# ViT block on one core: Relu of the feed-forward in its PSUM bank, the square by ScalarE from there, and a new order of steps

## The chip, the cores and the metric
One NeuronCore of one Trainium2 chip runs the whole computation as one program. The metric is device microseconds from start to end of one execution, as a median of several. Six actors matter: TensorE (PE, matmuls and transposes), VectorE (DVE), ScalarE (ACT), GpSimd (POOL), SyncE (SP, which only issues DMAs here) and the DMA engines. Each engine works off its own queue in order. They meet only at semaphores.

## The reference
64 images of 3x224x224 go through patch embedding, one attention block and one feed-forward block that ends in spiking neurons:

```python
h = patches(x) @ W.T + b                   # 196 patches of 768 values -> 256
h = concat([cls_tok, h])                   # 197 tokens
h = h + attention(layernorm(h)) @ Wo.T     # 16 heads of 16, silu(q), silu(k), silu(v), causal softmax
y = square(relu(layernorm(h) @ W_fc.T)) @ W_proj.T     # 256 -> 1024 -> 256
for _ in range(5):                         # spiking neuron
    reset = mem > 1; mem = 0.9 * mem + y - reset; spikes += mem > 1
h = h + spikes / 5
```

The change touches `square(relu(...))` alone.

## The kernel before
Two images are one pair: 394 token columns, features on the 128 partitions. 32 pairs go through a software pipeline. Every kind of work is a *step*, with an index: `ffn1_mm[3]` is the fourth of eight blocks of 128 hidden features, `st[17]` the transposed scores of head slot 17 (32 slots of image and head in a pair), and so on. `STEPS_AT` (line 98) gives each step a place, in units of which 32 make one period. `order()` (line 187) sorts all steps by their place modulo 32; the whole part is how many pairs the step lags behind or runs ahead. `run()` (line 375) walks this one list once for each period, and each engine takes its own steps from it. So the list *is* the order of each queue. The places are not used for anything else but the assignment of banks.

PSUM is eight banks in four families: D has three (embedding, projections, turns, feed-forward), S two (scores), T two (transposed scores), O one. `USES` (line 199) names for each use the step that opens a bank and the step that gives it back; `bank_uses()` (line 218) hands out the bank that comes free first by the places. `wait_full`, `wait_freed` and `wait_free` (lines 365 to 373) wait for the bank's matmuls, for its release, and for the release of the use before.

The steps that the text speaks of:
- *Layer norm 1*: `turn1_mm` (PE, L451) turns tokens to partitions, `turn1_out` (ACT, L652) copies them out, `stats1` (DVE, L814, L818) takes mean and variance, `rstd1` (POOL, L957 to L964) finds 1/sqrt by Newton steps, `apply1` (ACT, L658, four of them) normalizes, `back1_mm` (PE, L473, two) turns back, `back1_out` (ACT, L663) and `back1_rest` (DVE, L901) split into upper and lower part, and `qk_mm` (PE, L485 to L487) begins. `turn2`, `rstd2`, `back2` do the same ahead of the feed-forward.
- *Heads*: `score` (PE, L530, L532) and `smax` (DVE, L853, L857) find row maxima; `max_mm`, `max1`, `max2`, `max3` turn them and `max_rows` (SP, L418) sends them beside the queries by DMA; `st` (PE, L551 to L555) makes transposed scores in a T bank, `exp` (ACT, L747) writes the exponential to SBUF as f16, `p1` (ACT, L750) writes it again into the bank, `p2` (DVE, L868) takes the difference and frees the bank; `pv` (PE, L571 to L577) multiplies with V. `o` (DVE, L877, L880) adds and inverts, `o_div` (POOL, L1008) divides.
- *Output projection*: `ot_mm` (PE, L585), `ot_out` (ACT, L755), `wo_mm` (PE, L597). `g_mm` (PE, L519) spreads the norms of q and k, `q_hat` (DVE, L839) uses them.
- *Feed-forward*: `ffn1_mm` (PE, L612 to L614, six matmuls) fills a D bank; `relu` (ACT, L765) writes max(0, y) to one of two buffers `rr` in SBUF and frees the bank; `square_relu` (POOL, L1014) multiplies `rr` by itself into `hs`; `ffn2_mm` (PE, L624) multiplies with W_proj; `spikes` (DVE, L917 to L925) counts into `cn`, which is the same memory as `rr`. So `relu` waits for the product two blocks back, and the first two of a pair also for the store of the pair before.
- *Loads*: `load_x` (SP) fetches the patches of a pair, `restack` (SP, L411, L413) copies q and k parts into the stacked layout, twelve times a pair; the last ones need `part2_q` (POOL, L999).

## Time and profile before

| | |
|---|---|
| median of 3 runs | 2148.34 us (2147.91 to 2148.88) |
| the profiled execution | 2150.23 us |
| its span, first to last instruction | 2148.4 us |
| mean granted TensorE clock | 0.973 of full speed |
| ScalarE busy | 1455.8 us |
| GpSimd busy | 1047.8 us |

A row of a group of instructions has its line, the engine, the operation, what it writes and reads with shape and type, the count, the busy time, the mean of one, and after the second bar the engine's idle time just before them and what ended it. A busy TensorE is not a TensorE at its peak, since the ends of its matmuls are modelled. Idle time of an engine that doesn't set the end costs nothing.

### The profile page before, as it was taken

Reading aid. Unit: us, or ns where it says so; the run is one execution under the profiler, and the core shown is the slowest. Engines: PE = TensorE matmul, PEld = TensorE weight load, DVE = VectorE, ACT = ScalarE, POOL = GpSimd, SP = SyncE. Lnnn points to the kernel's source line nnn. Section 1 sums busy time; section 2 is a strip of 40 time slices with the busy share of each in tenths; the row PEclk is TensorE's granted clock in tenths of the full one; section 3 lists DMA queues with packets and bytes.
Section 4 is the critical chain, followed back from the end, with each engine's and each line's share of the span. In section 5 each row is a group of like instructions: output and inputs, shape, how many; then the busy total and the mean of one; then the engine's idle time right before and its main releaser. Section 6 shows DMA issues by size and latency. Waiting matters only on the chain.

```text
span 2148.4 us, 55000 instructions
## 1 busy us (share of the span) xinstructions
PE 2001.4 (93%) x18304; PEld 1547.3 (72%) x18304; DVE 1810.8 (84%) x7362; ACT 1455.8 (68%) x4001; POOL 1047.8 (49%) x2374
## 2 busy tenths in 40 slices
PE   4789999999999999999999999999999999999886
PEld 3567777777777777777777777777777777777664
DVE  4588888888889888888888888888888898888873
ACT  2467766667776767776676777666677667677651
POOL 1445454555545445545554554545554455455421
PEclk7689999999999999999999999999999999999998
DMA  3222221112222212222221222211122221122200
GB/s 137 78 60 70 78 78 54 55 59 66 77 78 78 55 43 67 69 77 78 63 60 45 66 77 77 78 54 55 59 66 77 77 66 56 46 66 54 55 10 16
DMA packets 74761, 138.61 MB, mean 65 GB/s; under 512 B 14576, under 2 KB 65648, under 8 KB 70256
## 3 DMA queue, kind: packets, MB, share of 16 engines
q1 hardware_dynamic: 74480, 135.09, 21.3%
q8 instruction: 149, 2.44, 0.5%
q14 instruction: 132, 1.08, 0.2%
HBM read 43.46 MB, written 12.91 MB: 26 GB/s over the span
## 4 chain that ended last, share of the span: by engine, by line
PE 78%; DVE 14%; ACT 3%; issue 2%; POOL 1%; DMA 0%; SPq 0%; ACTq 0%; DVEq 0%
PE bankD L624 15%; PE bankD L441 12%; PE bankD L597 4%; PE bankD L612 4%; PE bankT L555 4%; PE bankT L553 3%; PE bankS L532 3%; PE bankD L613 3%; PE bankD L614 3%; PE bankD L485 3%; DVE p L868 2%; PE bankD L486 2%; PE bankD L487 2%; DVE st L814 2%; PE bankT L551 2%
## 5 line engine op out<-in xcount | busy, mean ns | idle before, releaser
L747 ACT ACTIVATE p<-bankT 128x266 f16<-128x266 f32 x1024 | 394.4, 389 | 372.3 <-PE bankT L555 349.2
L868 DVE TENSOR_TENSOR p<-bankT,p 128x266 f16<-128x266 f32 x1024 | 417.2, 425 | 65.6 <-ACT bankT L750 62.5
L857 DVE CUSTOM_DVE_ANT_0 bankS<-bankS,rowmask 128x197 f32<-128x197 f32 x1024 | 409.2, 400 | 0.0
L750 ACT ACTIVATE bankT<-bankT 128x266 f32<-128x266 f32 x1024 | 389.9, 388 | 0.0
L624 PE MATMUL bankD<-hs,wproj 128*128 128x394 f32 x1024 | 373.7, 498 | 0.0
L853 DVE CUSTOM_DVE_ANT_0 bankS<-bankS,rowmask 69x69 f32<-69x69 f32 x1024 | 238.5, 233 | 91.5 <-PE bankS L532 80.7
L1014 POOL TENSOR_TENSOR hs<-rr 128x394 f32<-128x394 f32 x256 | 213.2, 843 | 208.9 <-ACT rr L765 208.9
L441 PE MATMUL bankD<-x_sb,wtok 128*128 128x392 f32 x768 | 285.7, 503 | 8.6 <-DMA btok<-b_tok 8.6
L555 PE MATMUL bankT<-keymask,eyeb 128*128 128x197 bf16 x1024 | 256.5, 252 | 0.0
L553 PE MATMUL bankT<-qst,kst 99*128 99x197 bf16 x1024 | 255.3, 250 | 0.0
L624 PEld LDWEIGHTS bankD<-hs,wproj 128*128 128x128 f32 x1024 | 180.3, 190 | 92.2
L532 PE MATMUL bankS<-kst,qst 96*128 96x197 bf16 x1024 | 238.6, 253 | 0.0
L551 PE MATMUL bankT<-qst,kst 99*128 99x69 bf16 x1024 | 203.4, 199 | 23.3 <-DVE p L868 17.6
L530 PE MATMUL bankS<-kst,qst 96*128 96x69 bf16 x1024 | 193.5, 200 | 10.2 <-DVE mx L857 5.2
L612 PE MATMUL bankD<-l2H,wfcH 128*128 128x394 f32 x512 | 195.9, 383 | 1.4 <-DVE l2L L906 1.2
L571 PE MATMUL bankO<-vst,p 128*128 128x51 bf16 x1024 | 189.0, 189 | 5.1 <-DVE o L877 5.1
L574 PE MATMUL bankO<-vst,p 69*128 69x51 bf16 x1024 | 186.8, 186 | 4.0 <-DVE p L868 3.9
L441 PEld LDWEIGHTS bankD<-x_sb,wtok 128*128 128x128 f32 x768 | 134.8, 191 | 74.0 <-DMA btok<-b_tok 8.6
L575 PE MATMUL bankO<-vst,p 128*128 128x51 bf16 x1024 | 187.7, 187 | 0.0
L576 PE MATMUL bankO<-vst,p 128*128 128x51 bf16 x1024 | 186.3, 185 | 0.0
L572 PE MATMUL bankO<-vst,p 69*128 69x51 bf16 x1024 | 186.3, 186 | 0.0
L577 PE MATMUL bankO<-vst,p 128*128 128x51 bf16 x1024 | 186.2, 185 | 0.0
(132 smaller groups left out, 6301.8 us busy)
## 6 DMA issues: line engine op xcount, KB each, us to landing
qst<-part SPq DMA_DIRECT2D x192, 197.0 KB, 3.3
kst<-part SPq DMA_DIRECT2D x192, 197.0 KB, 3.0
x_sb<-x_t SPq DMA_DIRECT2D x32, 1176.0 KB, 5.4
out_t<-rr SPq DMA_DIRECT2D x32, 394.0 KB, 3.3
qst<-mp SPq DMA_DIRECT2D x192, 6.2 KB, 1.9
...
wproj<-w_proj SPq DMA_DIRECT2D x1, 1024.0 KB, 10.2
...
```

The lines of the kernel that those rows point to most:

```text
L441: mm = pe.matmul(psum_of("embed", m, p)[:, 0:2 * PATCHES], wtok[:, k, m * P:(m + 1) * P], x_sb[:, k, :], start=(k == 0), stop=(k == KC - 1))
L532: pe.matmul(s[:, TAIL:PCOLS], qst[b][0:KROWS, at, q0 + TAIL:q0 + TOK], kst[b][0:KROWS, k0:k0 + TOK], start=True, stop=True).then_inc(full_ ...
L551: pe.matmul(t[:, 0:TAIL], kst[b][:, k0 + P:k0 + 2 * P], qst[b][:, at, q0 + P:q0 + TOK], start=True, stop=False, skip_group_check=True)
L553: pe.matmul(t[:, TAIL:PCOLS], kst[b][:, k0:k0 + P], qst[b][:, at, q0:q0 + TOK], start=False, stop=False, skip_group_check=True)
L555: pe.matmul(t[:, 0:TOK], eyeb[:, :], keymask[:, :], start=False, stop=True, skip_group_check=True).then_inc(full_of("st", n, p), 1)
L612: pe.matmul(y, upper, l2H[:, k, :], start=(k == 0), stop=False)
L624: mm = pe.matmul(psum_of("ffn2", m, p)[:, 0:T2], wproj[:, f, m * P:(m + 1) * P], hs[:, f, :], start=(f == 0), stop=(f == FC - 1))
L747: act.activation(p1[:, (SLOTS * p + n) % 3, 0:PCOLS], psum_of("st", n, p)[:, 0:PCOLS], ACT.Exp).then_inc(s_e1, 1)
L750: act.activation(psum_of("st", n, p)[:, 0:PCOLS], psum_of("st", n, p)[:, 0:PCOLS], ACT.Exp).then_inc(s_p1, 1)
L853: dve.tensor_tensor_reduce(out=head, in0=head, in1=rowmask[0:TAIL, 0:TAIL], scale=1.0, scalar=2 * NEG, op0=ALU.add, op1=ALU.max, accum_out ...
L857: dve.tensor_tensor_reduce(out=tail, in0=tail, in1=rowmask[:, TAIL:PCOLS], scale=1.0, scalar=2 * NEG, op0=ALU.add, op1=ALU.max, accum_out= ...
L868: dve.tensor_tensor(p2[:, (SLOTS * p + n) % 3, 0:PCOLS], psum_of("st", n, p)[:, 0:PCOLS], p1[:, (SLOTS * p + n) % 3, 0:PCOLS], ALU.subtrac ...
```

## The change
`relu` reads its bank and writes the result back to the same place of the same bank. It frees nothing; it counts up a semaphore of its own (`s_relu`). `square_relu` becomes a step of ScalarE: it waits for that count, reads the bank, writes the square to `hs` and frees the bank. GpSimd has no product any more, the buffers `rr` are gone, `cn` has memory of its own, and `ffn2_mm` waits for the release of the banks of both blocks in place of GpSimd's count. All places in `STEPS_AT` are new. The diff, cut to its core (of the table only some entries):

```diff
@@ -96,91 +96,91 @@
 STEPS_AT = {
...
-    "load_x": (-46.401,),
-    "turn1_mm": (-29.799, -28.059),
-    "back1_mm": (-23.997, -23.786),
-    "g_mm": (-9.510, -9.362, -6.612, -6.300),
-    "max_rows": (18.456, 41.548),
-    "ot_mm": (51.005, 55.314),
-    "ot_out": (50.793, 56.615),
-    "ffn1_mm": (68.118, 68.731, 69.016, 70.559, 70.683, 71.525, 75.461, 78.236),
-    "relu": (68.819, 70.652, 72.253, 73.013, 73.346, 75.149, 76.738, 78.884),
-    "square_relu": (68.722, 69.065, 69.209, 72.117, 72.653, 73.335, 73.897, 79.766),
...
+    "load_x": (-52.564,),
+    "turn1_mm": (-28.515, -27.401),
+    "back1_mm": (-23.455, -23.408),
+    "g_mm": (-10.330, -9.009, -7.650, -5.504),
+    "max_rows": (17.580, 25.737),
+    "ot_mm": (50.323, 57.565),
+    "ot_out": (53.083, 56.549),
+    "ffn1_mm": (68.857, 69.284, 69.494, 70.460, 70.760, 73.226, 75.523, 77.823),
+    "relu": (68.418, 68.946, 72.048, 72.902, 73.236, 74.551, 76.203, 78.297),
+    "square_relu": (68.562, 69.114, 72.084, 73.291, 73.478, 74.888, 76.601, 78.620),
...
 }
@@ -207,7 +207,7 @@
         "wo": ("D", [("wo_mm", m, "residual", m) for m in range(2)]),
         "turn2": ("D", [("turn2_mm", m, "turn2_out", m) for m in range(2)]),
         "back2": ("D", [("back2_mm", m, "back2_rest", m) for m in range(2)]),
-        "ffn1": ("D", [("ffn1_mm", f, "relu", f) for f in range(FC)]),
+        "ffn1": ("D", [("ffn1_mm", f, "square_relu", f) for f in range(FC)]),
         "ffn2": ("D", [("ffn2_mm", 4 * m, "spikes", 6 * m + STEPS - 1) for m in range(2)]),
         "s": ("S", [("score", n, "smax", n) for n in range(SLOTS)]),
         "max": ("S", [("max_mm", i, "max_rest", i) for i in range(2)]),
@@ -305,9 +305,8 @@
         st2, mv2, nw2 = sb("st2", [P, 4, 6]), sb("mv2", [P, 4, 2]), sb("nw2", [P, 3, 4])
         l2H = sb("l2H", [P, DC, T2], F32R)
         l2L = sb("l2L", [P, DC, T2], F32R)
-        rr = sb("rr", [P, 2, T2])
+        cn = sb("cn", [P, 2, T2])
         hs = sb("hs", [P, FC, T2])
-        cn = rr
 
         hrowsf = hs[:, 0:4, 0:6 * HEADS]
         hcolsf = th[:, :, 0:2 * P]
@@ -336,7 +335,7 @@
         s_m1, s_m2, s_m3, s_mrow = sem("max_part1"), sem("max_part2"), sem("max_part3"), sem("max_rows_in")
         s_e1, s_p1, s_pv = sem("exponentials_part1"), sem("exponentials"), sem("pv_done")
         s_rd, s_ot = sem("denominators_inverted"), sem("heads_divided")
-        s_hs, s_l2 = sem("ffn_hidden"), sem("l2_upper_half")
+        s_relu, s_l2 = sem("ffn_relu"), sem("l2_upper_half")
         s_wsplit, s_nm = sem("w_fc_split"), sem("norm_quarters")
         s_wp, s_psplit, s_ln = sem("projections_in"), sem("projections_split"), sem("ln_upper_half")
         s_cn, s_ow, s_out = sem("count_steps"), sem("out_ready"), sem("out_stored")
@@ -619,7 +618,8 @@
                 if quarter == 0:
                     wait_free(pe, "ffn2", m, p)
                 if m == 0:
-                    pe.wait_ge(s_hs, FC * p + 2 * quarter + 2)
+                    for f in (2 * quarter, 2 * quarter + 1):
+                        wait_freed(pe, "ffn1", f, p)
                 for f in range(2 * quarter, 2 * quarter + 2):
                     mm = pe.matmul(psum_of("ffn2", m, p)[:, 0:T2], wproj[:, f, m * P:(m + 1) * P], hs[:, f, :],
                                    start=(f == 0), stop=(f == FC - 1))
@@ -757,12 +757,13 @@
 
             def relu(p, b, f):
 
-                if p > 0 and f < 2:
-                    act.wait_ge(s_out, 16 * p)
-                if FC * p + f > 1:
-                    act.wait_ge(s_hs, FC * p + f - 1)
                 wait_full(act, "ffn1", f, p)
-                act.activation(rr[:, f % 2, :], psum_of("ffn1", f, p)[:, 0:T2], ACT.Relu).then_inc(free_of("ffn1", f, p), 1)
+                y = psum_of("ffn1", f, p)[:, 0:T2]
+                act.activation(y, y, ACT.Relu).then_inc(s_relu, 1)
+
+            def square_relu(p, b, f):
+                act.wait_ge(s_relu, FC * p + f + 1)
+                act.activation(hs[:, f, :], psum_of("ffn1", f, p)[:, 0:T2], ACT.Square).then_inc(free_of("ffn1", f, p), 1)
 
             run(act, {
                 "embed_out": embed_out, "turn1_out": lambda p, b, k: turn_out(p, k, "turn1"),
@@ -773,7 +774,7 @@
                 "exp": exp_half, "p1": exp_full, "ot_out": ot_out, "turn2_out": lambda p, b, k: turn_out(p, k, "turn2"),
                 "apply2": lambda p, b, t: apply(p, t, nw2, s_ln2, s_nt2),
                 "back2_out": back2_out,
-                "relu": relu})
+                "relu": relu, "square_relu": square_relu})
 
 
         @block.vector
@@ -1009,10 +1010,6 @@
                                    rd[:, g % 2, :, :].unsqueeze(3).broadcast_to([P, 2, 4, HD]),
                                    ALU.mult).then_inc(s_ot, 1)
 
-            def square_relu(p, b, f):
-                wait_freed(pool, "ffn1", f, p)
-                pool.tensor_tensor(hs[:, f, :], rr[:, f % 2, :], rr[:, f % 2, :], ALU.mult).then_inc(s_hs, 1)
-
             def split_w(p, b, half):
                 if p > 0:
                     return
@@ -1029,7 +1026,7 @@
                 "rstd1": lambda p, b, k: rstd(p, mv1, nw1, s_ag1, s_ln1),
                 "over_norm": over_norm, "gate": gate, "rest_v": rest_v, "part2_v": part2_v, "part2_q": part2_q,
                 "max3": max3, "o_div": divide, "rstd2": lambda p, b, k: rstd(p, mv2, nw2, s_ag2, s_ln2),
-                "square_relu": square_relu, "split_w": split_w})
+                "split_w": split_w})
 
 
 def kernel(x, cls_tok, L0_tok_W, L0_tok_b, L0_attn_Wq, L0_attn_Wk, L0_attn_Wv, L0_attn_Wo, L0_attn_q_scale,
```

The places give these orders of the queues (worked out from the two tables; index in brackets).

TensorE, from turn1_mm[1] to qk_mm[0]:

```text
before: turn1_mm[1] ffn1_mm[0] st[13] ffn1_mm[1] st[14] st[15] score[0] pv[12] ffn1_mm[2] score[1] score[2]
        pv[13] pv[14] st[16] pv[15] st[17] score[3] ffn1_mm[3] score[4] ffn1_mm[4] score[5] score[6] st[18]
        ffn1_mm[5] score[7] back1_mm[0] back1_mm[1] pv[16] score[8] st[19] pv[17] score[9] qk_mm[0]
after:  turn1_mm[1] ffn1_mm[0] score[0] score[1] ffn1_mm[1] st[14] ffn1_mm[2] pv[12] st[15] score[2] pv[13]
        pv[14] st[16] st[17] score[3] pv[15] ffn1_mm[3] score[4] score[5] ffn1_mm[4] st[18] score[6] pv[16]
        score[7] back1_mm[0] back1_mm[1] st[19] score[8] ffn1_mm[5] pv[17] score[9] qk_mm[0]
```

ScalarE, beside it:

```text
before: p1[11] back2_out[0] back2_out[1] max1[1] turn1_out[0] exp[12] turn1_out[1] max2[1] p1[12] exp[13] p1[13]
        part0_v[3] exp[14] relu[0] p1[14] exp[15] p1[15] exp[16] relu[1] p1[16] exp[17] p1[17] apply1[0]
        apply1[1] relu[2] apply1[2] relu[3] apply1[3] relu[4] exp[18] back1_out[0] back1_out[1]
after:  p1[11] back2_out[0] back2_out[1] max1[1] turn1_out[0] exp[12] p1[12] turn1_out[1] max2[1] relu[0] exp[13]
        square_relu[0] p1[13] exp[14] p1[14] relu[1] square_relu[1] exp[15] p1[15] exp[16] p1[16] exp[17] p1[17]
        part1_v[1] apply1[0] apply1[1] relu[2] apply1[2] square_relu[2] apply1[3] relu[3] relu[4]
        square_relu[3] back1_out[0] square_relu[4] exp[18] back1_out[1]
```

VectorE, from stats1[1]:

```text
before: stats1[1] o[2] p2[12] p2[13] smax[0] p2[14] p2[15] smax[1] smax[2] o[3] smax[3] p2[16] smax[4] smax[5]
after:  stats1[1] p2[12] p2[13] o[2] smax[0] p2[14] smax[1] smax[2] p2[15] smax[3] o[3] p2[16] smax[4] p2[17]
```

TensorE and ScalarE at the second ot_mm:

```text
before: PE  ot_mm[1] st[2] score[23] pv[1] st[3] score[24] g_mm[2] g_mm[3] score[25] v_mm[1] wo_mm[0] wo_mm[1]
        ACT exp[2] part0_q[1] p1[2] ot_out[1] tanh_v[1] exp[3]
after:  PE  g_mm[2] st[2] score[24] st[3] ot_mm[1] g_mm[3] wo_mm[0] wo_mm[1]
        ACT exp[2] p1[2] ot_out[1] exp[3]
```

GpSimd, from o_div[7] to rstd1:

```text
before: o_div[7] rest_v[0] part2_q[0] o_div[0] rstd2 part2_v[0] part2_q[1] part2_q[2] rest_v[1] part2_q[3] max3[1]
        o_div[1] rstd1
after:  o_div[7] rest_v[0] part2_q[0] rstd2 part2_q[1] part2_q[2] part2_q[3] part2_v[0] o_div[0] o_div[1]
        rest_v[1] max3[1] rstd1
```

In the new assignment back1_mm[0] opens the D bank of ffn1 block 2, back1_mm[1] that of block 3, ffn1_mm[5] that of block 4; before, back1_mm[1] opened the bank that relu[4] frees and ffn1_mm[5] that of relu[2]. st[n] opens the T bank that p2[n-2] frees, in both.

## Rows read from the trace of the kernel before
**Rows 1.** The page, part 1: busy time, share of the span, instructions.
```profile
PE 2001.4 (93%) x18304; PEld 1547.3 (72%) x18304; DVE 1810.8 (84%) x7362; ACT 1455.8 (68%) x4001; POOL 1047.8 (49%) x2374
```
**Rows 2.** Stretches, one period: us; PE, PEld, DVE, ACT, POOL busy; clock; DMA; GB/s.
```profile
985.27:1048.45 63.18, 61.17 (x572) 47.42 (x573) 55.82 (x230) 45.26 (x126) 32.57 (x74) 1.00 0.22 66
```
**Rows 3.** Who waited for whom, TensorE, 429.03 to 1885.89: total, times, longest.
```profile
PE bankD L519 <- ACT oT L755: 23.3, 23, 1.0
PE bankD L485 <- DVE lnL L901: 10.3, 23, 0.5
PE bankT L551 <- DVE p L868: 6.6, 23, 0.6
```
**Rows 4.** Groups of instructions of ScalarE, GpSimd and VectorE, whole span.
```profile
L747 ACT ACTIVATE p<-bankT 128x266 f16<-128x266 f32 x1024 | 394.4, 389 | 372.3 <-PE bankT L555 349.2 <-PE bankO L577 18.6
L750 ACT ACTIVATE bankT<-bankT 128x266 f32<-128x266 f32 x1024 | 389.9, 388 | 0.0
L765 ACT ACTIVATE rr<-bankD 128x394 f32<-128x394 f32 x256 | 126.6, 496 | 10.8 <-PE bankD L614 9.7 <-POOL hs L1014 1.1
L687 ACT ACTIVATE sq<-th 128x394 fp32r<-128x394 f32 x128 | 61.5, 535 | 1.0 <-DVE th L822 1.0
...
L1014 POOL TENSOR_TENSOR hs<-rr 128x394 f32<-128x394 f32 x256 | 213.2, 843 | 208.9 <-ACT rr L765 208.9
...
L920 DVE SCALAR_TENSOR_TENSOR rr<-bankD,rr 128x394 f32<-128x394 f32 x256 | 143.1, 559 | 2.6
```
**Rows 5.** Order of time, TensorE, 1004 to 1018.5: start, length, instruction, idle before.
```profile
1004.32 0.63 PE L451 MATMUL bankD<-eyef,hA 128*128 128x128 f32 x4 [0.16 <-DVE l2L L906]
...
1008.54 0.43 PE L612 MATMUL bankD<-l2H,wfcH 128*128 128x394 f32 x1
...
1009.72 0.21 PE L530 MATMUL bankS<-kst,qst 96*128 96x69 bf16 x1
...
1015.22 0.99 PE L473 MATMUL bankD<-eyef,nt 128*128 128x128 f32 x8
...
1017.48 0.42 PE L485 MATMUL bankD<-lnH,wqkH 128*128 128x394 f32 x1 [0.45 <-DVE lnL L901]
```
**Rows 6.** Order of time, ScalarE, the same stretch.
```profile
1004.98 0.60 ACT L652 ACTIVATE nt<-bankD 128x512 f32<-128x512 f32 x1
...
1013.29 0.49 ACT L765 ACTIVATE rr<-bankD 128x394 f32<-128x394 f32 x1
1013.67 0.60 ACT L658 ACTIVATE nt<-nt,nw 128x256 f32<-128x256 f32 x1
...
1014.54 0.60 ACT L658 ACTIVATE nt<-nt,nw 69x256 f32<-69x256 f32 x1
```
**Rows 7.** Order of time, GpSimd, the end of rstd1.
```profile
1011.09 0.20 POOL L964 TENSOR_SCALAR nw<-nw 128x4 f32<-128x4 f32 x1
```
**Rows 8.** Order of time, VectorE, the same stretch.
```profile
1006.54 0.56 DVE L877 TENSOR_REDUCE o<-bankO 128x136 f32<-128x408 f32 x1
...
1007.26 0.73 DVE L868 TENSOR_TENSOR p<-bankT,p 128x266 f16<-128x266 f32 x2
...
1010.23 0.22 DVE L853 CUSTOM_DVE_ANT_0 bankS<-bankS,rowmask 69x69 f32<-69x69 f32 x1
...
1010.69 0.27 DVE L853 CUSTOM_DVE_ANT_0 bankS<-bankS,rowmask 69x69 f32<-69x69 f32 x1
```
**Rows 9.** Order of time, TensorE and ScalarE, around the second ot_mm.
```profile
1044.41 0.51 PE L585 MATMUL bankD<-eyef,ot 128*128 128x128 f32 x4
...
1046.33 0.49 ACT L755 ACTIVATE oT<-bankD 128x394 f32<-128x394 f32 x1
...
1046.96 0.44 PE L519 MATMUL bankD<-g_sb,hcols 128*128 128x198 f32 x2 [1.01 <-ACT oT L755]
```
**Rows 10.** SyncE's issues in order of time; the page, part 6: KB and landing.
```profile
1006.45 1.81 SPq L418 DMA_DIRECT2D qst<-mp  x3
...
qst<-mp SPq DMA_DIRECT2D x192, 6.2 KB, 1.9
```

More of the change, by code:

```diff
@@ L181 @@
[L181 to L183 removed]
+    "load_x": (-52.564,),
+    "embed_mm": (-35.717, -34.653, -34.402, -32.818, -31.494, -31.490),
+    "embed_out": (-33.343, -30.399),
+    "turn1_mm": (-28.515, -27.401),
+    "turn1_out": (-28.244, -27.739),
+    "stats1": (-29.001, -29.000),
+    "rstd1": (-27.822,),
+    "apply1": (-24.186, -24.106, -23.941, -23.890),
@@ new lines @@
+    "recip": (-12.242,),
+    "gate": (-11.282,),
+    "g_mm": (-10.330, -9.009, -7.650, -5.504),
+    "q_hat": (-9.236, -7.884, -6.764, -6.528),
+    "part0_q": (-8.291, -6.888, -6.134, -4.032),
+    "rest_q": (-8.097, -5.445, -1.972, -1.785),
+    "part1_q": (-6.953, -3.866, -0.531, -0.195),
+    "part2_q": (-0.481, -0.301, -0.190, -0.185),
+    "restack": (-13.087, -12.890, -11.743, -10.708, -10.640, -7.872, -7.820, -7.356, -7.346, -7.293, -7.242,
+        -6.702),
+    "v_mm": (-11.453, -4.678, -3.985, -2.237),
@@ new lines @@
+    "tanh_v": (-9.281, -4.448, -3.300, -1.309),
+    "silu_v": (-9.608, -4.699, -0.189, 0.880),
+    "part0_v": (-8.416, -2.032, -0.730, -0.185),
+    "rest_v": (-1.575, 1.467, 6.004, 6.122),
+    "part1_v": (-5.123, 7.632, 9.687, 10.054),
+    "part2_v": (-0.004, 5.683, 9.979, 11.909),
+    "score": (4.885, 5.246, 5.658, 6.434, 6.503, 6.556, 8.356, 8.516, 9.149, 9.447, 10.153, 11.021, 11.290,
+        13.461, 13.834, 14.986, 15.969, 16.931, 17.576, 17.774, 18.916, 21.443, 22.095, 23.161, 25.149,
+        27.190, 28.924, 29.030, 30.933, 31.372, 32.507, 32.580),
@@ new lines @@
+    "o_div": (32.006, 32.434, 38.254, 42.481, 45.424, 48.918, 50.390, 61.549),
+    "ot_mm": (50.323, 57.565),
+    "ot_out": (53.083, 56.549),
+    "wo_mm": (58.686, 59.091),
+    "residual": (58.378, 58.508),
+    "turn2_mm": (60.019, 60.328),
+    "turn2_out": (60.413, 61.802),
+    "stats2": (60.505, 60.584),
+    "rstd2": (63.669,),
+    "apply2": (64.960, 64.965, 65.063, 65.251),
+    "back2_mm": (66.978, 67.001),
+    "back2_out": (66.452, 67.110),
+    "back2_rest": (66.137, 66.187),
+    "ffn1_mm": (68.857, 69.284, 69.494, 70.460, 70.760, 73.226, 75.523, 77.823),
```

84 lines of the change are left out of this document (24 added, 60 removed), and 30 rows, old and new, of the table STEPS_AT.

## The prediction, made before the result was known
> **What bounds the kernel now.** I read the costliest groups of the page first, then two whole periods in the stretches view, then who waited for whom on TensorE, and last the order of time in the two places where TensorE stands. The page gives TensorE 93% of the span, VectorE 84%, ScalarE 68%, GpSimd 49% [rows 1]. One pair of images takes 63.18 us (from one start of wo_mm to the next), TensorE is busy for 61.17 of them, and its clock is at 1.00, the 2.4 GHz level [rows 2]. So between fill and drain the kernel is bound by TensorE's own queue, and an edit is worth what it takes from, or adds to, the time in which that queue stands. The waits of 23 periods name three such places: a g step waits for ot_out on ScalarE (23.3 us over 23 of them, 1.0 each), qk_mm for the rest of back1 (10.3, 0.45 each), an st for a p2 on VectorE (6.6, 0.29 each) [rows 3]. A fourth, turn1_mm waiting for back2_rest, is 0.16 long [rows 5]. About 30 such periods lie in the run: 0.1 us in a period is 3 us of the time.
>
> **The product leaves GpSimd.** It did 256 products of 843 ns, 213.2 us, with the longest idle ahead of them of any of its groups; nobody but two relus waited for them, 1.1 us in all, as the row of the relu has it [rows 4]. ffn2_mm never stood for them. The gain on the path is 1 us at most; I take 0. The waits on the store and on the product that relu loses are the same 1.1 us.
>
> **ScalarE gets the square.** A relu from the bank to SBUF takes 496 ns for 394 columns [rows 4]. A relu back into its bank is not in this trace: the nearest rows are the two exponentials, which differ only in where they write, 389 ns to SBUF and 388 to the bank [rows 4]. Below it is bounded by that 388 (it has 128 columns more) and above by 535, the square from SBUF [rows 4]; I take 496, the row of its own shape, for both relu and square. 256 squares are 127 us (99 to 137): ScalarE goes from 1455.8 to about 1583 us, 74%. It is idle for 18 us of each period (63.18 less 45.26) [rows 2], so as a sum the 4 us in a period are hidden by its waits for TensorE. If that cover is gone at a place, each square costs its spacing from the next instruction, about 0.38 us as a relu and the next apply stand (1013.29 to 1013.67) [rows 6].
>
> The Trainium skill (ScalarE: Activation LUTs, the notes under "Profile — clean up before approximating") says ScalarE writes to PSUM with less latency than to SBUF. By that each relu would get shorter; by the two exponentials it doesn't, 388 against 389 [rows 4]. The same page gives 186 ns + 0.833 ns an element for an activation with immediates: an estimate of 514 ns for 394, where the row has 496; by the page each stretch of three relus or squares would be 0.05 us longer, 2 us in the run. I keep the row.
>
> **The new wait.** square_relu waits for its own engine's relu. In the order written out the two stand side by side for blocks 1 and 5; the others have one step between, or more. The nearest row for such a self-wait is the spike step on VectorE: 2.6 us over 256 [rows 4]. So its price is the overlap of two neighbours that is lost (0.1 us) to that plus 0.2; I take 0.1, twice in a period. Queued behind it are exponentials of the same block of heads, which have until the next free T bank.
>
> **The bank is held longer.** ffn1's bank comes free after the square, one ScalarE step or more later. With three D banks, what this costs is read from the queue ahead of the step that opens the bank next.
>
> **From turn1_mm[1] to qk_mm[0].** Here the chain turn, statistics, rstd on GpSimd, apply, turn back is longer than TensorE's work beside it. I walk it, in us from the start of turn1_mm[1].
> Before: turn1_out[1] at 0.66 (1004.98 less 1004.32), rstd ready at 6.97 (1011.29), the fourth apply from 10.22 to 10.82, back1_mm[0] at 10.90, qk_mm[0] at 13.16 with its 0.45 idle [rows 5 to 7].
> After, by the new order, with the same durations:
> - p1[12] now stands ahead of turn1_out[1], and turn1_mm[0] comes later: turn1_out[1] goes to about 1.05. o_div[1] no longer stands between the statistics and rstd, which gives 0.2 back. rstd is ready at about 7.15.
> - p2[12] at 2.6, p2[13] at 3.45 (behind p1[13], which now has relu[0] and square_relu[0] ahead), o[2] at 3.8 (0.72 to the next start), smax[0] at 4.5 (0.46), p2[14] at 5.0, then smax[1] and smax[2] ahead of p2[15], which so runs from 6.3 to 6.7 [rows 8]. st[17] stands right behind st[16] on TensorE and opens the T bank that p2[15] frees. TensorE is there at 5.7: it stands for 1.0 us. In the order before p2[15] came right after p2[14].
> - exp[17] at 7.2, p1[17], part1_v[1] (0.3, newly there): first apply at 8.1, the fourth, with relu[2] and square_relu[2] among them, ends at 10.95. back1_mm[0] at 11.0. TensorE has one ffn1 step less in this stretch now (1.18 us [rows 5]) and is there at 10.25: 0.75.
> - back1_mm[1] opens the bank of ffn1 block 3, and ahead of that square stand relu[3] and relu[4]: 0.38 + 0.38 + 0.5 behind the fourth apply's start and 0.5 [rows 6], so 12.1 against 11.4: 0.7. In the order before this bank needed a relu that was right behind the apply.
> - square_relu[4] and exp[18] stand ahead of back1_out[1]: 13.0; its rest at 13.6 to 14.1; qk_mm[0] at 14.3. ffn1_mm[5], now between, uses the time but ends at the same 14.3.
> So 14.3 in place of 13.16. This stretch holds one pv less than before (0.16), which lies elsewhere now: +1.3 us.
>
> **Ahead of it**, turn1_mm[1]'s own wait: back2_rest[0] is done about 0.15 earlier against it, and its 0.16 idle (0.3 from start to start) is inside my 14.3: -0.3.
>
> **The g step.** Before, ot_out[1] started at 1046.33, with exp[2], part0_q[1] and p1[2] ahead of it, and g_mm started 0.63 later; ot_mm[1] had been issued at 1044.41 [rows 9]. After, g_mm[3] stands right behind ot_mm[1] and only exp[2] and p1[2] ahead of ot_out[1]: 0.51 for the transposes, 0.03, and 0.63 again, less the 0.34 in which ot_mm issues: 0.8 us lost where it was about 1.15. -0.35. The stall doesn't go, since the cover behind ot_mm[1] goes with it.
>
> **The rest.** The same walk finds no place where TensorE stands over 0.1: score[12] finds smax[10] done 0.9 us ahead, g_mm[0] its gate by over 1 us, ffn2_mm its squares by 1.5. On SP, load_x moves up from behind restack's side to before max_rows[0], max_rows[1] stands right behind the last restack; part2_q[3] has part2_v[0] and rest_v[1] no longer ahead on GpSimd, so the stacks land earlier. Three max_rows transfers are issued in 1.81 us from 1006.45 and land 1.9 later [rows 10]: 5.2 to 5.8 before, 0.4 later after, while st[16] wants them at 5.45. I price that at 0, since st[17] waits to 6.7 for p2[15]; without that cover 0.2 to 0.8. Fill and drain (2148.4 less 30 periods, 253 us) keep their chains; 0, give or take 5 us.
>
> Sum: +1.3 - 0.3 - 0.35 = +0.65 us in a period, times 30: +19.5. The profiled execution took 2150.23 (span 2148.4), 1.9 above the median of 2148.34; the same 19.5 go on either: 2169.7 and 2167.8.
>
> **Rivals.**
> 1. *VectorE is ahead at p2[15]* (the other side). If smax[1] and smax[2] are done before p1[15] is, st[17] doesn't stand, ScalarE gets to apply a good 1 us earlier, and rstd at 7.15 is what the chain starts from: fourth apply ends at 10.0, qk_mm[0] about 13.0. Then 13.0 - 13.16 + 0.15 - 0.3 - 0.35 = -0.65 in a period: 2148.3 - 19.5 = 2129. It decides from p2[15] starting below about 5.3. For it: VectorE is 84% busy, with idle of its own; against: three steps of 0.46, 0.35 and 0.46 stand between o[2] and it.
> 2. *The waits only trade places*: the chain gains 0.6 somewhere that my walk gives away, for example since relu[3] and relu[4] find ScalarE idle: within 4 us of 2148.
> 3. *The max_rows transfers become the wait*: landing at 6.5 or later, they hold st[16] and with it exp[16], p1[16] and the applies, one for one; 0.5 more in a period: 2183. For it: the margin is 0.1 to 0.7 now, and max2[1] is behind the later turn1_out[1].
> The edit doing something else than it says is no rival: the instructions are given by line.
>
> **How the numbers follow.** Forecast (2155 to 2178, +0.2 to +1.0 in a period) 0.48; rival 1 (2122 to 2140) 0.27; rival 2 (2144 to 2152) 0.12, of which 0.03 on either side beyond 0.2%; rival 3 (2176 to 2192) 0.13. About 0.2% (4.3 us) is what a measurement here can tell from no change. Faster 0.30, same 0.07, slower 0.63. The range leaves out the outer half of rival 1 and a third of rival 3: 2128 to 2184.
>
> **What would show it.** Right: a period of about 63.8; st (L551) waiting for p2 (L868) by about 1 us once a period; turn back (L473) waiting, once for apply, once for a square; qk_mm's wait gone; a g step still waiting for ot_out, a little less; ScalarE at 74%, squares of 496 ns. Wrong: no wait of L551 over 0.5, or a fourth apply ending within 10.2 us of turn1_mm[1]. The forecast fails if the VectorE order is not the bound I take it for, or if a place I walked as covered isn't.

## The result, and the profile after

The changed kernel takes **2189.73 us** (median of 4 runs, 2189.02 to 2191.23) against 2148.12 us before (median of 4, 2146.28 to 2148.88): a ratio of **1.0193, 95% interval 1.0182 to 1.0205**. It is slower by 41.6 us, where the forecast had 19.5 and its range ended at 2184. The sign was right, the size was not, and the time lies outside the range.

The page of the changed kernel, part 1:

```profile
PE 2014.9 (92%) x18304; PEld 1556.7 (71%) x18304; DVE 1799.4 (82%) x7362; ACT 1571.0 (72%) x4257; POOL 826.6 (38%) x2118
```

Against [rows 1], ScalarE has 256 instructions and 115 us more, GpSimd 256 instructions and 221 us less. The groups of ScalarE show what was bought:

```profile
L766 ACT ACTIVATE hs<-bankD 128x394 f32<-128x394 f32 x256 | 126.7, 496 | 2.2
L762 ACT ACTIVATE bankD<-bankD 128x394 f32<-128x394 f32 x256 | 120.9, 480 | 16.8 <-PE bankD L613 16.7
```

The square takes the 496 ns that were forecast. Now the stretches view of the changed kernel: one period, from a start of wo_mm to the next; then the stretch from turn1_mm[1] to qk_mm[0] (columns as in [rows 2]):

```profile
1004.15:1068.67 64.52, 61.55 (x573) 47.64 (x573) 55.45 (x230) 48.81 (x135) 25.66 (x66) 1.00 0.22 65
...
1024.20:1038.59 14.39, 12.27 (x123) 10.30 (x123) 11.30 (x55) 13.18 (x37) 6.47 (x22) 1.00 0.25 87
```

A period grew from 63.18 [rows 2] to 64.52: 1.34 us, and 30 of them are 40.2 of the 41.6 us, so fill and drain gave about 1. The clock is at the 2.4 GHz level (1.00) in both. The same stretch before, in the same view:

```profile
1004.32:1017.48 13.16, 12.44 (x126) 10.52 (x126) 11.26 (x55) 11.11 (x31) 9.11 (x25) 1.00 0.28 100
```

So the stretch grew by 1.23 and the rest of the period (64.52 - 14.39 = 50.13, before 63.18 - 13.16 = 50.02) by 0.11. In the stretch ScalarE is busy for 13.18 of 14.39 us, 92%, where it was 84% before: the share of 72% over the whole run says nothing of it. Who waited for whom on TensorE, in 23 periods (429 to 1930), which answers to [rows 3]:

```profile
PE bankT L550 <- DVE p L869: 17.0, 23, 0.8
PE bankD L472 <- ACT hs L766: 16.1, 23, 0.7
PE bankD L518 <- ACT oT L755: 15.7, 23, 0.7
PE bankD L472 <- ACT nt L658: 11.2, 23, 0.5
PE bankT L550 <- DMA qst<-mp: 0.8, 3, 0.5
```

st's wait for p2 went from 6.6 to 17.0, turn back got two waits that it didn't have (for a square, for an apply), qk_mm's 10.3 is gone, the g step's 23.3 is 15.7. The order of time on TensorE has each of them once:

```profile
1024.20 0.63 PE L450 MATMUL bankD<-eyef,hA 128*128 128x128 f32 x4
...
1030.87 0.21 PE L550 MATMUL bankT<-qst,kst 99*128 99x69 bf16 x1 [0.80 <-DVE p L869]
...
1035.16 0.56 PE L472 MATMUL bankD<-eyef,nt 128*128 128x128 f32 x4 [0.49 <-ACT nt L658]
...
1036.43 0.54 PE L472 MATMUL bankD<-eyef,nt 128*128 128x128 f32 x4 [0.70 <-ACT hs L766]
...
1038.59 0.42 PE L484 MATMUL bankD<-lnH,wqkH 128*128 128x394 f32 x1
...
1060.69 0.19 PE L571 MATMUL bankO<-vst,p 69*128 69x51 bf16 x1
1060.96 0.20 PE L573 MATMUL bankO<-vst,p 69*128 69x51 bf16 x1
...
1066.96 0.51 PE L584 MATMUL bankD<-eyef,ot 128*128 128x128 f32 x4
1068.15 0.44 PE L518 MATMUL bankD<-g_sb,hcols 128*128 128x198 f32 x2 [0.68 <-ACT oT L755]
1068.67 0.57 PE L596 MATMUL bankD<-oT,wo 128*128 128x394 f32 x1
```

And ScalarE from the step ahead of the first apply on, where relus and squares stand among the applies and ahead of back1_out (L663):

```profile
1031.95 0.41 ACT L715 ACTIVATE vst<-tv 69x256 bf16<-69x256 f32 x1
1032.26 1.08 ACT L658 ACTIVATE nt<-nt,nw 128x256 f32<-128x256 f32 x2
1033.23 0.48 ACT L762 ACTIVATE bankD<-bankD 128x394 f32<-128x394 f32 x1
1033.65 0.58 ACT L658 ACTIVATE nt<-nt,nw 128x256 f32<-128x256 f32 x1
1034.14 0.48 ACT L766 ACTIVATE hs<-bankD 128x394 f32<-128x394 f32 x1
1034.52 0.59 ACT L658 ACTIVATE nt<-nt,nw 69x256 f32<-69x256 f32 x1
1035.01 0.86 ACT L762 ACTIVATE bankD<-bankD 128x394 f32<-128x394 f32 x2
1035.80 0.49 ACT L766 ACTIVATE hs<-bankD 128x394 f32<-128x394 f32 x1
1036.18 0.49 ACT L663 ACTIVATE lnH<-bankD 128x394 fp32r<-128x394 f32 x1
```

### The profile page after: what moved, and what is told of

Its sections match the earlier page's. It is cut to its first block, busy times and chain, and to the rows that moved or that the text cites. A ratio compares the mean times of both kernels' runs of the same rounds, so it can differ in the third digit from the quotient of the medians.

```text
span 2189.4 us, 54842 instructions
## 1 busy us (share of the span) xinstructions
PE 2014.9 (92%) x18304; PEld 1556.7 (71%) x18304; DVE 1799.4 (82%) x7362; ACT 1571.0 (72%) x4257; POOL 826.6 (38%) x2118
## 4 chain that ended last, share of the span: by engine, by line
PE 71%; DVE 12%; ACT 11%; issue 3%; POOL 2%; DMA 0%; SPq 0%; ACTq 0%; DVEq 0%; POOLq 0%
PE bankD L624 12%; PE bankD L440 11%; PE bankD L596 4%; PE bankT L554 3%; PE bankT L552 3%; ACT nt L658 3%; PE bankD L611 3%; PE bankS L531 3%; PE bankD L450 3%; PE bankD L484 2%; PE bankD L613 2%; PE bankD L612 2%; PE bankD L485 2%; PE bankD L486 2%; DVE p L869 2%
## 5 line engine op out<-in xcount | busy, mean ns | idle before, releaser
L747 ACT ACTIVATE p<-bankT 128x266 f16<-128x266 f32 x1024 | 399.1, 390 | 345.7 <-PE bankT L554 341.5
L869 DVE TENSOR_TENSOR p<-bankT,p 128x266 f16<-128x266 f32 x1024 | 427.6, 423 | 97.8 <-ACT bankT L750 94.2
L750 ACT ACTIVATE bankT<-bankT 128x266 f32<-128x266 f32 x1024 | 399.8, 390 | 0.0
L624 PE MATMUL bankD<-hs,wproj 128*128 128x394 f32 x1024 | 382.2, 503 | 0.0
L612 PE MATMUL bankD<-l2L,wfcH 128*128 128x394 f32 x512 | 177.6, 347 | 0.0
```

Source lines behind the costliest of these rows:

```text
L612: pe.matmul(y, upper, l2L[:, k, :], start=False, stop=False)
L624: mm = pe.matmul(psum_of("ffn2", m, p)[:, 0:T2], wproj[:, f, m * P:(m + 1) * P], hs[:, f, :], start=(f == 0), stop=(f == FC - 1))
L747: act.activation(p1[:, (SLOTS * p + n) % 3, 0:PCOLS], psum_of("st", n, p)[:, 0:PCOLS], ACT.Exp).then_inc(s_e1, 1)
L750: act.activation(psum_of("st", n, p)[:, 0:PCOLS], psum_of("st", n, p)[:, 0:PCOLS], ACT.Exp).then_inc(s_p1, 1)
L869: dve.tensor_tensor(p2[:, (SLOTS * p + n) % 3, 0:PCOLS], psum_of("st", n, p)[:, 0:PCOLS], p1[:, (SLOTS * p + n) % 3, 0:PCOLS], ALU.subtrac ...
```

## The experiments

The theory that they started from: the cost is ScalarE's queue between rstd and back1, which the new instructions lengthen and the new order only half clears; and beside it small new waits in the rest of the period, which take back what the g step and turn1_mm gained. The rival theories: that it is the banks, held longer by the square; or that the waits of the rest are separate prices, so that each can be taken away by itself.

In the tables and below, "stretch" is turn1_mm[1] to qk_mm[0] and "rest" is the period less the stretch, in us, by the starts in the trace.

### 1. The instructions and the order, each alone

**Instructions new, order old.** Each square stands right behind its relu:

```diff
...
-    "relu": (68.418, 68.946, 72.048, 72.902, 73.236, 74.551, 76.203, 78.297),
-    "square_relu": (68.562, 69.114, 72.084, 73.291, 73.478, 74.888, 76.601, 78.620),
+    "relu": (68.819, 70.652, 72.253, 73.013, 73.346, 75.149, 76.738, 78.884),
+    "square_relu": (68.820, 70.653, 72.254, 73.014, 73.347, 75.150, 76.739, 78.885),
...
```

> The new instructions (Relu in the bank, square by ScalarE) in the order of before, each square right behind its relu. Chain theory (what costs is how many ScalarE steps stand in the chain from turn1_mm[1] to qk_mm[0]): there relu[1] to relu[4] now bring four squares and their self-waits, 0.5 us each, so qk_mm[0] comes some 2 us later after turn1_mm[1] than 13.16, and the time is about 2148 + 57 = 2205 (2190 to 2215), slower than with the new order. Order theory (only the new order costs): 2148, within 5. Flat theory (the 256 squares and the longer hold of the banks cost the same 41 us in any order): 2190.

**Instructions old, order new** (the kernel before with the new table of times):

> The instructions of before (product on GpSimd, buffers rr) in the new order. Chain theory: st[17] still waits for p2[15], about 0.8 us, and relu[4] waits for a product that stands behind rest_v[2] and rest_v[3] on GpSimd; qk_mm[0] at 13.5 to 14.4 after turn1_mm[1]; 2165 to 2190. Flat theory (the instructions cost, the order doesn't): 2148, within 5.

| | median | ratio to before (95%) | period | stretch | rest | growth x 30 |
|---|---|---|---|---|---|---|
| before | 2149.44 | 1 | 63.18 | 13.16 | 50.02 | |
| order alone | 2171.17 | 1.0104 [1.0089, 1.0119] | 63.97 | 13.81 | 50.16 | 23.7 |
| instructions alone | 2246.0 | 1.0453 [1.0438, 1.0469] | 66.69 | 15.40 | 51.29 | 105.3 |
| both (the change) | 2189.73 | 1.0193 [1.0182, 1.0205] | 64.52 | 14.39 | 50.13 | 40.2 |

(The kernel before is given as it ran beside the first two, the change as in the result.)

Both halves cost: the order 22 us by itself, the instructions 97 in the order before, and 19 in the new one (2189.73 - 2171.17). (In the row of the instructions alone the period shown is a long one; the one ahead of it is 66.52, with a rest of 51.12.) But the 22 are the price of the new order with the old instructions, and these have a wait in it that the change doesn't have. The group of the relu in that kernel, and who waited on TensorE for its bank:

```profile
L763 ACT ACTIVATE rr<-bankD 128x394 f32<-128x394 f32 x256 | 126.1, 492 | 53.0 <-POOL hs L1012 30.0 <-PE bankD L612 23.0
PE bankD L610 <- ACT rr L763: 14.2, 24, 0.6
```

relu[4] stands for GpSimd's product right ahead of back1_out[0], 0.97 us at 1025.73, and the ffn1 step that opens its bank (L610) stands 0.60 us for it. How much of the 22 us this is, no run tells, so the 22 can't be taken as a part of the 41.6. That the instructions alone would cost 97 was a miss: 2205 had been expected. The old order has places that wait for a square at once, as who waited for whom on TensorE shows for that kernel:

```profile
PE bankD L516 <- ACT oT L753: 22.3, 22, 1.0
PE bankT L548 <- DVE p L867: 16.0, 45, 0.6
PE bankD L609 <- ACT hs L764: 13.7, 23, 0.6
PE bankD L482 <- DVE lnL L900: 11.1, 23, 0.5
PE bankD L470 <- ACT hs L764: 10.1, 23, 0.4
PE bankD L470 <- ACT nt L656: 7.8, 23, 0.3
```

With [rows 3] beside it: the g step's wait (L516) and qk_mm's (L482) stay as they were, st's for p2 (L548) goes from 6.6 to 16.0, and three come on top, once in every period: an ffn1 step (L609) and turn back (L470) for the square of an earlier block, and turn back for an apply.

### 2. The relus left out

The kernel without its relus leaves that part out of the computation; the square reads what the matmuls wrote.

```diff
-            def relu(p, b, f):
-                wait_full(act, "ffn1", f, p)
-                y = psum_of("ffn1", f, p)[:, 0:T2]
-                act.activation(y, y, ACT.Relu).then_inc(s_relu, 1)
...
             def square_relu(p, b, f):
-                act.wait_ge(s_relu, FC * p + f + 1)
+                wait_full(act, "ffn1", f, p)
```

> The changed kernel without its 256 relus: this leaves the Relu out of the computation, the square reads the matmul's result at once. Chain theory: three ScalarE steps (relu[2], relu[3], relu[4]) leave the stretch from rstd to back1_mm[1], and relu[0], relu[1] the one ahead of p2[15]; back1_mm[0] comes 0.4 earlier and back1_mm[1] 1.1; qk_mm[0] at about 13.2 instead of 14.4: 2190 - 36 = 2154 (2148 to 2165). If ScalarE's load in that stretch is not the cause (VectorE's or GpSimd's chain is): within 8 us of 2190.

2159.81 us, 1.0052 [1.0037, 1.0067]; the period at 1013 us is 63.18, stretch 13.08, rest 50.11. ScalarE's count and busy time are those of before again (4001, 1476.0), in the new order. Eight instructions less took 1.34 us from the period, all but 0.03 of it in the stretch; 30 x 0 isn't the 10 us that the time is above before, though. They are a new wait, which most periods don't have. The waits of 23 periods on TensorE, and then two st steps in order of time:

```profile
PE bankT L550 <- DMA qst<-mp: 12.7, 9, 1.9
```

```profile
1400.50 0.21 PE L550 MATMUL bankT<-qst,kst 99*128 99x69 bf16 x1 [0.38 <-DMA qst<-mp]
1464.88 0.21 PE L550 MATMUL bankT<-qst,kst 99*128 99x69 bf16 x1 [1.48 <-DMA qst<-mp]
```

In 9 of 23 periods st[16] stands for max_rows' transfers, 1.4 us each, 12.7 in all; the two rows are 64.38 apart, 1.2 over the undisturbed period. That is rival 3, out from under its cover: while ScalarE is late, the waits of the stretch hide it (in the changed kernel st waited 0.8 us in all for transfers), and as soon as ScalarE is quick enough the transfers are next.

### 3. The stretch: p2[15] ahead of two smax steps

```diff
...
-        35.353, 36.180, 37.484, 38.268, 39.493, 40.615, 41.769, 42.249, 44.604, 45.295, 45.935, 46.240,
+        35.353, 36.180, 37.484, 37.500, 39.493, 40.615, 41.769, 42.249, 44.604, 45.295, 45.935, 46.240,
...
```

> The changed kernel with p2[15] right behind p2[14] on VectorE, ahead of smax[1] and smax[2], as in the order of before. Chain theory: the 0.80 us that st[17] waits in each period shrinks to what the max_rows transfers leave (0.1 to 0.4), apply1 starts 0.4 to 0.8 earlier, and so qk_mm[0]: 2190 less 12 to 24 us, 2166 to 2178. If the apply chain is set by rstd or by ScalarE's sum and not by st[17], the wait only moves to back1_mm[0]: 2190, within 3.

2176.33 us, 1.0125 [1.0108, 1.0142]; period 64.08, stretch 13.95, rest 50.13. As expected: one VectorE step moved past two others is worth 13 us, and all of it lies in the stretch. st[17]'s wait halves and doesn't go:

```profile
...
PE bankT L548 <- DVE p L867: 7.5, 21, 0.4
```

The order of time on VectorE says why it doesn't:

```profile
1021.27 0.44 DVE L867 TENSOR_TENSOR p<-bankT,p 128x266 f16<-128x266 f32 x1 [0.45 <-ACT bankT L748]
```

p2[15] now starts 5.73 us into the stretch (1021.27 less 1015.54), after 0.45 of idle in which VectorE waits for ScalarE's second exponential. Rival 1 needed 5.3: ScalarE isn't there by then.

### 4. Whose wait is it: the bank's, or the queue's?

The relu goes back to SBUF and frees the bank, as before the change (with its waits for the buffer); the square reads SBUF, still on ScalarE:

```diff
...
-                act.activation(y, y, ACT.Relu).then_inc(s_relu, 1)
+                act.activation(rr[:, f % 2, :], psum_of("ffn1", f, p)[:, 0:T2], ACT.Relu).then_inc(free_of("ffn1", f, p), 1)
...
-                act.activation(hs[:, f, :], psum_of("ffn1", f, p)[:, 0:T2], ACT.Square).then_inc(free_of("ffn1", f, p), 1)
+                act.activation(hs[:, f, :], rr[:, f % 2, :], ACT.Square).then_inc(s_hs, 1)
```

> The changed kernel, same order and same assignment of banks, but relu writes to the SBUF buffers of before and frees the bank itself; the square is still ScalarE's, read from the buffer. It separates the longer hold of the bank from the load on ScalarE's queue. Queue theory (the ScalarE steps between the fourth apply and back1_out[1] set qk_mm[0], and back1_mm[1]'s wait for a square hides behind them): back1_mm[1] starts 0.5 to 0.9 us earlier, but back1_out[1] hardly: qk_mm[0] at 14.2 after turn1_mm[1] instead of 14.39, 2180 to 2190. Bank theory (the hold costs): the whole 0.95 us of that wait goes, qk_mm[0] at 13.4 to 13.6: 2160 to 2166.

2187.92 us, 1.0177 [1.0162, 1.0192]; period 64.51, stretch 14.36, rest 50.15. Within the intervals nothing changed. In its order of time on TensorE the wait of back1_mm[1] for a square isn't there (eight transposes in one go), and qk_mm[0] has a wait in its place:

```profile
1021.58 0.63 PE L452 MATMUL bankD<-eyef,hA 128*128 128x128 f32 x4
...
1032.65 1.01 PE L474 MATMUL bankD<-eyef,nt 128*128 128x128 f32 x8 [0.50 <-ACT nt L659]
...
1035.94 0.42 PE L486 MATMUL bankD<-lnH,wqkH 128*128 128x394 f32 x1 [0.57 <-issue]
```

The view names no releaser for that wait. VectorE's order of time shows it: back1_rest[1] (`lnL`) waits for ScalarE's back1_out[1] and ends 0.1 us ahead of qk_mm[0], which needs it.

```profile
1035.27 0.57 DVE L906 TENSOR_TENSOR lnL<-bankD,lnH 128x394 fp32r<-128x394 f32 x1 [0.51 <-ACT lnH L664]
```

So in this order the queue decides, not the bank: ScalarE reaches back1_out[1] behind the same relus and squares, whoever holds the bank meanwhile. The variant isn't quite even: its squares take 36 ns more each (the last section), and back1_out[1] starts 13.16 us into the stretch where it starts 13.01 in the change. A gain of up to 0.15 us in a period, 5 us, from the earlier release may be hidden by that; the 24 us or more of the bank theory are not there.

### 5. Shorter ways to back1

relu[3] is moved ahead of the fourth apply and square_relu[3] ahead of relu[4], so that the squares are done sooner, and exp[18] behind back1_out[1]; then the same with p2[15] early.

```diff
-        36.194, 36.556, 36.892, 37.282, 38.681, 38.736, 41.609, 41.989, 42.948, 43.403, 45.190, 45.746,
+        36.194, 36.556, 36.892, 37.282, 38.681, 38.736, 41.670, 41.989, 42.948, 43.403, 45.190, 45.746,
...
-    "relu": (68.418, 68.946, 72.048, 72.902, 73.236, 74.551, 76.203, 78.297),
-    "square_relu": (68.562, 69.114, 72.084, 73.291, 73.478, 74.888, 76.601, 78.620),
+    "relu": (68.418, 68.946, 72.048, 72.105, 73.236, 74.551, 76.203, 78.297),
+    "square_relu": (68.562, 69.114, 72.084, 72.500, 73.478, 74.888, 76.601, 78.620),
```

> The changed kernel with three places changed on ScalarE: relu[3] ahead of the fourth apply, square_relu[3] right behind it and ahead of relu[4], exp[18] behind back1_out[1]. Queue theory: back1_mm[0] comes 0.38 us later, back1_mm[1] 0.4 earlier, qk_mm[0] 0.2 to 0.45 earlier after turn1_mm[1]: 6 to 13 us less, 2177 to 2184. Rival (back1_mm[0] by the fourth apply is what counts): 11 us more, 2201.

> These three places and p2[15] behind p2[14]. Alone the p2 move gave 13.8 us. If both shorten the same chain at different links, the gains add: 2157 to 2170. If st[17]'s wait and the queue behind the applies hide each other: no less than the better of the two alone, 2176.

Both missed, and neither is faster than without the move: 2195.19 us, 1.0208 [1.0193, 1.0223] (the traced execution took 2191.3), period 64.52, stretch 14.40; with p2[15] early 2176.58 us, 1.0134 [1.0115, 1.0153], period 64.12, stretch 13.98. The waits of the first:

```profile
PE bankD L470 <- ACT nt L656: 20.7, 23, 0.9
...
PE bankD L609 <- ACT hs L764: 7.2, 23, 0.3
```

The square's wait at back1_mm[1] is gone. In its place the one for the applies at back1_mm[0] is longer (20.7 against 11.2; back1_mm[0] starts 11.37 us into the stretch, 0.41 later, by the relu now ahead of the fourth apply), and ffn1_mm[5], which stands ahead of qk_mm[0], waits for square_relu[4] (L609). back1_out[1] did come earlier, 12.76 us into the stretch in place of 13.01; what held qk_mm[0] was now the bank of block 4, which its square frees. So here the longer hold counts, though it didn't in experiment 4; the two edits together were not run. All relus and squares of the stretch are still on the way to qk_mm[0], ahead of the applies or ahead of ffn1_mm[5], and this change of their places among themselves gave nothing.

Then a step was taken out of it: part1_v[1], 0.31 from start to start ahead of the first apply (1031.95 to 1032.26 above), is moved past the stretch, on top of p2[15] early.

```diff
-    "part1_v": (-5.123, 7.632, 9.687, 10.054),
-    "part2_v": (-0.004, 5.683, 9.979, 11.909),
+    "part1_v": (-5.123, 9.680, 9.687, 10.054),
+    "part2_v": (-0.004, 6.260, 9.979, 11.909),
```

> The changed kernel with p2[15] behind p2[14], and part1_v[1] moved on ScalarE from ahead of the first apply to behind back1_out[1] (part2_v[1] behind o_div[2] on GpSimd, which would wait for it). Queue theory: one ScalarE step of 0.31 us less ahead of the applies; qk_mm[0] at 13.6 to 13.7 after turn1_mm[1] instead of the 13.95 of the p2 move alone, 9 us less: 2167 (2163 to 2171). Rival (rstd sets the first apply now): 2176, within 3.

2166.78 us, 1.0092 [1.0075, 1.0109]; period 63.75, stretch 13.63, rest 50.12. This one came as expected: 0.31 us less ahead of the first apply took 0.32 from the stretch (13.95 to 13.63), and the time fell by 9.6 us, or by 7.5 as a distance from the kernel before as it ran beside each (26.9 and 19.3 us above it). It is the best version of the changed kernel that I found, still slower than before.

### 6. The rest of the period: take its waits away

q_hat[2], for which wo_mm[0] waits behind the g step, is moved ahead:

```diff
-    "q_hat": (-9.236, -7.884, -6.764, -6.528),
+    "q_hat": (-9.236, -7.884, -7.500, -6.528),
```

> The changed kernel with q_hat[2] ahead of spikes[7] on VectorE. In the changed kernel g_mm[3] lasts 0.52 us to wo_mm[0] where a g step takes 0.30: wo_mm[0] opens the bank that q_hat[2] frees, and q_hat[2] ends at the time at which wo_mm[0] starts. Theory: the g step's gain of 0.35 us that I had predicted was taken back there; moved ahead, q_hat[2] gives 0.2 us in each period, 6 us: 2184 (2181 to 2187). Rival: wo_mm[0] waits for ot_out[1], which comes at the same time; then nothing: 2190, within 2.

2193.47 us, 1.0208 [1.0193, 1.0224]; stretch 14.38, rest 50.22. From the g step to wo_mm[0] it is 0.28 now, and 0.52 in the changed kernel (1068.15 to 1068.67 above). The 0.24 turned up elsewhere: v_mm behind a pv step lost 0.29 more than in the changed kernel, and the time didn't fall. The g step still stands for 0.7 us, and what ends its wait is now q_hat on VectorE:

```profile
PE bankD L516 <- DVE th L838: 15.8, 22, 0.7
```

Then the cover behind ot_mm[1] was given back, so that the g step no longer stands:

```diff
-    "q_hat": (-9.236, -7.884, -6.764, -6.528),
+    "q_hat": (-9.236, -8.120, -7.500, -6.528),
...
-    "ot_mm": (50.323, 57.565),
-    "ot_out": (53.083, 56.549),
+    "ot_mm": (50.323, 56.600),
+    "ot_out": (53.083, 56.200),
```

> The changed kernel with q_hat[1] and q_hat[2] earlier on VectorE, ot_mm[1] ahead of st[2] on TensorE and ot_out[1] ahead of exp[2] on ScalarE: st[2], score[24] and st[3] stand between ot_mm[1] and g_mm[3] again. Theory (the stall at g_mm[3], 0.84 us from start to start, is there since nothing covers the way through ScalarE): 0.5 to 0.9 us less in each period, 15 to 27 us: 2163 to 2175. Rival (ot_mm[1] now waits for the bank of q_hat[1] by as much): 2184 to 2190.

2187.8 us, 1.0184 [1.0169, 1.0200]; stretch 14.38, rest 50.19. A miss of 13 us or more. Its waits:

```profile
...
PE bankD L516 <- ACT oT L753: 0.5, 3, 0.2
```

The g step's wait is gone from 15.7 to 0.5, and none of its 0.66 us a period came out. From start to start, st behind wo_mm loses 0.22 and v_mm behind pv 0.29 more than in the changed kernel. Neither is in the waits view: a row's idle time is counted from the end of the matmuls ahead, and these still run (0.18 us long where the next starts 0.03 later, in a pv). The like edit to the kernel before, ot_out alone:

```diff
-    "ot_out": (50.793, 56.615),
+    "ot_out": (50.793, 55.700),
```

> The kernel of before with one place changed: ot_out[1] right behind exp[2] on ScalarE, ahead of part0_q[1] and p1[2]. Theory (TensorE's queue is the bound and its stall at the g step, 1.16 us from start to start, is set by ScalarE's order): g_mm starts 0.8 us earlier, 0.5 to 0.85 us in each period: 2124 to 2134. Rival (the period is set by another chain and the wait moves on to it): 2148, within 3.

2149.57 us, 1.0002 [0.9993, 1.0012]; stretch 13.15, rest 50.03: no change, with an interval of 0.1% on either side. Its waits, where [rows 3] has 23.3 for the g step:

```profile
PE bankD L496 <- DVE th L837: 10.9, 23, 0.6
...
PE bankD L517 <- ACT oT L753: 9.7, 23, 0.4
```

13.6 us left the g step, and 10.9 stand at v_mm[1] (L496, for q_hat[2]). The new place also gave g_mm[2] rather than g_mm[3] the bank of ot, so it isn't the wait alone that moved. Last, the same with two VectorE steps of the stretch moved as well:

```diff
...
-        36.517, 36.616, 37.458, 37.526, 38.945, 39.969, 41.791, 42.087, 43.437, 45.147, 45.950, 46.189,
+        36.440, 36.450, 37.458, 37.526, 38.945, 39.969, 41.791, 42.087, 43.437, 45.147, 45.950, 46.189,
...
```

> The kernel of before with that move and p2[12], p2[13] ahead of o[2] on VectorE. Theory: st[14]'s wait (0.43 us from start to start) goes as well and ScalarE reaches apply1 that much earlier, so that qk_mm[0] comes 0.3 to 0.45 us earlier after turn1_mm[1]: 9 to 14 us less than with the first move alone: 2112 to 2122. Rival (rstd sets the applies): the same as with the first move, within 3.

2144.4 us, 0.9979 [0.9970, 0.9988]; period 63.01, stretch 12.98, rest 50.03. The stretch gave 0.18 and the time 4 to 5 us. That beats both kernels, if barely, and again through the stretch alone; 2112 to 2122 had been expected.

**What holds the rest.** The traces of these kernels have it, and it is VectorE. Some 18.3 us behind qk_mm[0] ffn2_mm is done and VectorE begins the first step of spikes. From there it has no idle longer than 0.04 us for nearly 20 us, until a stats1 step (L814 before, L815 after) waits for ScalarE. This is so in all but a few of the 22 or 23 periods, in the kernel before, in the change, in g_cover and in the others of this experiment. The stretch in the kernel before, in the change and in g_cover, columns as in [rows 2]:

```profile
1035.74:1055.36 19.62, 18.49 (x155) 13.59 (x152) 19.44 (x62) 10.37 (x29) 6.06 (x10) 1.00 0.13 33
1056.87:1076.37 19.50, 18.65 (x158) 13.68 (x156) 19.32 (x62) 11.59 (x31) 3.57 (x7) 1.00 0.19 51
1054.34:1073.93 19.59, 19.11 (x158) 13.68 (x156) 19.38 (x62) 11.67 (x31) 3.59 (x7) 1.00 0.21 56
```

VectorE is busy for 99% of it, and it ends at the same distance from qk_mm[0] (38.2 to 38.3 us at its next wait) whatever was done to the g step, which stands in its middle. The chain of work that ended last (the page's part 4, in order of time) agrees. In the change it has 4.0 us on VectorE in the rest, then TensorE, and 1.1 us on ScalarE ahead of the g step. In g_cover the part on ScalarE is gone, and the chain is on VectorE alone from the first step of spikes to the addition of the output projection (`h`, L885):

```profile
1054.34 0.58 DVE cn L916
...
1069.74 0.49 DVE h L885
```

In the kernel before with ot_out[1] moved it is on VectorE too, from the same step of spikes to the q_hat that v_mm[1] waits for. So the rest has two chains of nearly the same length, TensorE's with its waits and, over 20 us of it, VectorE's queue without any, and a wait taken out of the first leaves the second. That is read from the traces and fits the three edits that gave nothing; a kernel with less work on VectorE in this stretch was not run.

## Why the prediction missed

**The step that failed is "the rest".** The forecast was a sum of +0.65 us a period: +1.14 for the stretch (14.3 in place of 13.16), +0.16 for a pv taken to have moved out of it, -0.3 ahead of it, -0.35 for the g step, and 0 for everything else, since "the same walk finds no place where TensorE stands over 0.1". It priced the g step's 0.35 as time won because TensorE would wait less there; that VectorE's queue is as long as TensorE's in that part of the period was in none of its terms. Stretch and rest, forecast and measured:

| | forecast | measured |
|---|---|---|
| stretch | +1.14 | +1.23 |
| rest of the period | -0.49 | +0.11 |
| period | +0.65 | +1.34 |

Of the 0.69 that was missed, 0.60 (18 us in the run) lies in the rest.

- **The two gains in it came and paid nothing.** From start to start the g step loses 0.84 where it lost 1.15 (0.8 had been forecast), and turn1_mm[1] 0.07 where it lost 0.31. Against that, 0.22 at wo_mm[0] for q_hat[2], 0.24 at the last pv for p2[31] (1060.69 to 1060.96 above, where two such steps are 0.03 apart), and 0.14 at max_mm, three places that my walk passed as covered. They are 0.60, more than the two gains of 0.55. The step that moved from the stretch to the rest is st[13], by the orders of the queues, and not a pv: three matmuls less in the stretch, 123 for 126, and 0.20 us from start to start, not 0.16. These losses are counts of mine from starts (the idle that a row shows is shorter, or none), and with the st's 0.20 they make +0.25 of the rest, of which 0.11 was measured: 0.14 of small gains have no place.
- **It isn't that three places were overlooked and could be repaired.** With the g step's wait taken away the rest stayed at 50.19, with wo_mm's at 50.22; in the order before, with 13.6 us gone from the g step, at 50.03. In every kernel here but that of the new instructions in the old order, the rest lies between 50.02 and 50.22. So pricing a shorter wait there as time won was the error in kind. For the g step the reason is in the traces: VectorE runs through that part without idle for nearly 20 us, 99% busy, and the chain goes over it as soon as TensorE's wait is gone (experiment 6). For turn1_mm[1]'s 0.3, which lies behind that part, the small losses and st[13] are all that the traces show against it, and no run separates them.

**Where the steps held.** The stretch by its points, in us from the start of turn1_mm[1]: p2[15] forecast at 6.3, measured 6.18 (1030.38 less 1024.20); the first apply 8.1 and 8.06; the end of the fourth 10.95 and 10.91; back1_mm[0] 11.0 and 10.96; qk_mm[0] 14.3 and 14.39. back1_mm[1] waits 0.70 for a square where 0.7 was forecast, and qk_mm[0] has no wait. st[17]'s wait shows 0.80 where 1.0 was forecast. That walk, made by durations of the trace before in the new order, is right to about 0.1 us at every point of the stretch, and so for one of the two parts of the sum.

**The product** left GpSimd without a gain, as taken; relu's 1.1 us of waits for it went with it. **The square** is 496 ns as taken; **the relu into its bank** is 480, not 496, which is 16 ns x 256 = 4 us of ScalarE's time. ScalarE is at 72% where 74% was forecast: 1571.0 us, 12 below the sum. **The bank held longer** costs at most 5 us in this order (experiment 4); what I took for its price at back1_mm[1] is in the main the price of the queue ahead of the square, and would be paid at qk_mm[0] without it. That the cover counted as a sum ("idle for 18 us of each period") is no cover here is what the forecast said, and the stretch bears it out: ScalarE is 92% busy there.

**The rivals.** Rival 1 (2129) fell twice: p2[15] starts at 6.18, and put ahead of its smax steps at 5.73, since ScalarE's exponentials are not done. Rival 2 had the right kind of thing, waits that trade places, and the wrong place: the trade is in the rest and eats the gains there, while the stretch keeps its loss. Rival 3 (2183) is not what happened, though the time lies in its 2176 to 2192: st waited 0.8 us in all for transfers; with the relus left out its wait is there in 9 of 23 periods. The range ended 6 us short, because it held no case in which the -0.65 of gains came to nothing; with the rest at 0.11 and the stretch at its forecast 14.3, the sum would have been 1.14 + 0.11 = 1.25 a period, 37.5 us, 2186.
